# A graph network and expert layer on one core: two of a pair's eight low-part subtractions move from VectorE to GpSimd, and one rounding moves ahead

**Trace summary.** How to read it: one execution, slowest core, us unless ns; L and a number is a source line. 1 busy time by engine, 2 the same in 40 slices (tenths; PEclk the granted TensorE clock), 3 DMA queues, 4 the chain that set the end, 5 groups by cost and what they waited for, 6 DMA issues and landing times.

```text
span 637.1 us, 9373 instructions
## 1 busy us (share of the span) xinstructions
PE 579.9 (91%) x2900; PEld 455.4 (71%) x2900; DVE 533.8 (84%) x801; ACT 409.1 (64%) x582; POOL 246.3 (39%) x348
## 2 busy tenths in 40 slices
PE   2999999999899999999999958899978989889997
PEld 2877777778665555666787747897877777777875
DVE  5999869859899999997687897565569999999996
ACT  3863889976585555565465626334468788877883
POOL 4025888449938999057004215960000000000000
PEclk9999999999899999999999979799979999999999
DMA  8998133333300000067076039745567998999961
GB/s 301 333 338 304 66 133 133 133 133 132 133 2 1 2 1 1 1 225 252 1 281 247 1 113 328 253 131 171 159 191 239 321 316 281 311 307 317 311 218 67
DMA packets 58554, 114.41 MB, mean 180 GB/s; under 512 B 5605, under 2 KB 38757, under 8 KB 58506
## 3 DMA queue, kind: packets, MB, share of 16 engines
q1 hardware_dynamic: 57898, 112.96, 51.3%
q0 software_dynamic: 160, 0.66, 0.2%
q10 hardware_dynamic: 448, 0.20, 0.1%
HBM read 112.74 MB, written 1.05 MB: 179 GB/s over the span
## 4 chain that ended last, share of the span: by engine, by line
PE 44%; DVE 28%; ACT 9%; issue 9%; POOL 6%; DMA 2%; DVEq 1%; SPq 0%; ACTq 0%; POOLq 0%
DVE wlo L1753 14%; PE ps L1900 9%; PE ps L1902 8%; PE ps L1901 8%; ACT whi L1044 3%; PE ps L2133 3%; PE ps L2418 2%; POOL pen L723 2%; POOL oh_src L725 2%; ACT nf L901 2%; PE ps L1868 2%; ACT chunk_gap L896 2%; POOL pen L730 1%; DVE wlo L1194 1%; DVE ps L1381 1%
## 5 line engine op out<-in xcount | busy, mean ns | idle before, releaser
L1381 DVE SCALAR_TENSOR_TENSOR ps<-ps,xt 128x1024 f32<-128x1024 f32 x79 | 96.5, 1222 | 2.5 <-PE ps L1926 2.4
L838 ACT ACTIVATE whi<-raw 128x2048 fp32r<-128x2048 f32 x44 | 83.1, 1909 | 22.8 <-PE ps L2133 6.6
L1194 DVE TENSOR_TENSOR wlo<-raw,whi 128x2048 fp32r<-128x2048 f32 x39 | 88.5, 2290 | 8.6 <-ACT whi L838 8.2
L1753 DVE TENSOR_TENSOR wlo<-raw,whi 128x1536 fp32r<-128x1536 f32 x40 | 69.9, 1755 | 18.4 <-ACT whi L1044 18.2
L1900 PE MATMUL ps<-whi,nT 128*128 128x512 f32 (+1 forms) x200 | 79.6, 398 | 0.3 <-DVE wlo L1753 0.3
L1901 PE MATMUL ps<-whi,nT 128*128 128x512 f32 (+1 forms) x200 | 76.3, 381 | 0.0
L1902 PE MATMUL ps<-wlo,nT 128*128 128x512 f32 (+1 forms) x200 | 76.3, 381 | 0.0
L1924 PE MATMUL ps<-tab_src,ring 128*128 x146 | 64.9, 445 | 7.9 <-issue 4.5
L801 POOL COPY pick_twice<-pick 128x256 f32<-128x256 f32 (+1 forms) x18 | 9.5, 560 | 153.5 <-PE ps L1868 153.3
L1044 ACT ACTIVATE whi<-raw 128x1536 fp32r<-128x1536 f32 x40 | 59.0, 1484 | 12.9 <-PE ps L1902 8.7
L1926 PE MATMUL ps<-tab_dst,ring 128*128 x146 | 58.2, 399 | 0.0
(11 more groups left out here) (365 smaller groups left out, 1463.1 us busy)
## 6 DMA issues: line engine op xcount, KB each, us to landing
raw<-in_L_ffn_values_up_dram SPq DMA_DIRECT2D x102, 256.0 KB, 3.9
raw_third<-n_L_ffn_values_down_dram SPq DMA_DIRECT2D x54, 256.0 KB, 4.1
raw_fourth<-n_L_ffn_values_down_dram SPq DMA_DIRECT2D x48, 256.0 KB, 4.3
raw<-in_L_gnn_W_hh_dram SPq DMA_DIRECT2D x8, 1024.0 KB, 5.9
raw<-in_L_gnn_W_oo_dram SPq DMA_DIRECT2D x8, 1024.0 KB, 7.3
raw<-in_L_gnn_W_ho_dram SPq DMA_DIRECT2D x8, 1024.0 KB, 4.9
raw<-in_L_gnn_W_hn_dram SPq DMA_DIRECT2D x8, 1024.0 KB, 5.0
raw<-in_L_gnn_W_on_dram SPq DMA_DIRECT2D x8, 1024.0 KB, 5.6
```

What stands on the lines that cost most here:

```text
L838: nc.scalar.activation(half(whi, s, j, down), half(raw, s, j, down), ACT.Copy)\
L1194: nc.vector.tensor_tensor(half(wlo, s, j, down), half(raw, s, j, down), half(whi, s, j, down).bitcast(F32), ALU.subtract)\
L1381: nc.vector.scalar_tensor_tensor(out=bank(q, 2), in0=bank(q, 2), scalar=0.0, in1=wa_b[:], op0=ALU.max, op1=ALU.mult, accum_out=logit[:, i: ...
L1753: nc.vector.tensor_tensor(ring_half(wlo, n, j), ring_half(raw, n, j), ring_half(whi, n, j).bitcast(F32), ALU.subtract).then_inc(lo_ready[n ...
```

**Starting point.**

| what | value |
|---|---|
| median of 3 runs | 637.13 us (636.58 to 637.74) |
| span of the profiled execution | 637.1 us |
| PE busy | 579.9 us, 91% |
| DVE (VectorE) busy | 533.8 us, 84% |
| ACT (ScalarE) busy | 409.1 us, 64% |
| POOL (GpSimd) busy | 246.3 us, 39% |
| DVE wlo L1753 on the chain that ended last | 14% of the span |
| low parts of 128x1536 on DVE, the ones from raw | 40 of 1755 ns |
| low parts of 128x1536, from raw_third and raw_fourth | 20 of 1843 ns, 20 of 1753 ns |
| high parts of 128x1536 on ACT, from raw | 40 of 1484 ns |

**Task.**

```python
def _L0_ffn_ref(x, hasher_w, keys, values_down, values_up, scale):
    h = jnp.einsum('btd,pd->btp', x, hasher_w)
    sim = jnp.einsum('btp,np->btn', h, keys)
    vals, idx = jax.lax.top_k(sim, TOP_K)
    w = jax.nn.softmax(vals, axis=-1)
    out = jnp.zeros_like(x)
    for k in range(TOP_K):
        ik = idx[..., k]
        vd = values_down[ik]
        vu = values_up[ik]
        proj = jax.nn.silu(jnp.einsum('btd,btdp->btp', x, vd))
        o = jnp.einsum('btp,btpd->btd', proj, vu)
        out = out + o * w[..., k:k + 1]
    return x + out * scale
...
x = x + _L0_gnn_ref(_layernorm(x, axis=-1), ...)
x = x + _L0_ffn_ref(_layernorm(x, axis=-1)[None], ...)[0]
```

**Patch.** GpSimd forms the second half of the low part of each pair's second up unit, and that of the next pair's second down unit. Each waits for ScalarE's high part and, as the counter asks, for VectorE's first half of the same unit. GpSimd's copies of the picking matrices are issued in another order, two pairs ahead. ScalarE makes the second high half of the second up unit ahead of the activation instead of after the turned weights. On SyncE the up units use the registers loaded for the down units of the same experts instead of loading their own.

```diff
             sp.wait_ge(list_ready, 1)
+            twins_of = {}
             for n, (kind, k) in enumerate(units):
-                first = TWINS * k + (HOTS * TWINS if kind in ("down", "up") else 0)
-                twins = nc.values_load_multi_w_load_instructions(
-                    by_rank[0:1, first:first + TWINS], engines=[sp.engine], min_val=0, max_val=XT - 1,
...
+                tile = k + (HOTS if kind in ("down", "up") else 0)
+                if n in down_units:
+                    first = TWINS * tile
+                    twins_of[tile] = nc.values_load_multi_w_load_instructions(
+                        by_rank[0:1, first:first + TWINS], engines=[sp.engine], min_val=0, max_val=XT - 1,
...
+                twins = twins_of[tile]
@@ GpSimd
+            def pool_lo(n):
+
+                pool.wait_ge(hi_ready[n % 2], 2 * turn_of(n) + 2)
+                pool.wait_ge(lo_ready[n % 2], 2 * turn_of(n) + 1)
+                nc.gpsimd.tensor_tensor(ring_half(wlo, n, 1), ring_half(raw, n, 1), ring_half(whi, n, 1).bitcast(F32),
+                                        ALU.subtract).then_inc(lo_ready[n % 2], 1)
+
+            write_twice(0)
+            write_twice(1)
             for i in range(PAIRS):
-                write_twice(i)
+                if i + 2 < PAIRS:
+                    write_twice(i + 2)
+                if i:
+                    pool_lo(up_unit(i - 1, 1))
+                if i < PAIRS - 1 and len(sides(i + 1)) == 2:
+                    pool_lo(down_unit(i + 1, 1))
@@ ScalarE
                 if len(sides(i)) == 2:
                     send_across(i, 1)
+                ring_hi(up_unit(i - 1, 1), (1,))
                 cold_silu(i)
                 sum_hi_part(i - 1, 0, 0)
                 sum_hi_part(i - 1, 0, 1)
                 put_part(i)
                 cold_gT_hi(i)
-                ring_hi(up_unit(i - 1, 1), (1,))
@@ VectorE, first pair
                     ring_lo(nxt[1], (0,))
                     x_lo_part(1, 1)
-                    ring_lo(nxt[1], (1,))
                     x_lo_part(1, 2)
@@ VectorE, later pairs
                 cold_gT_lo(i)
-                ring_lo(up_unit(i - 1, 1), (1,))
...
                 for n in nxt[1:]:
-                    ring_lo(n)
+                    ring_lo(n, (0,))
```

More of the change, by code:

```diff
@@ L620, in _ @@
             sp.wait_ge(list_ready, 1)
+            twins_of = {}
             for n, (kind, k) in enumerate(units):
-                first = TWINS * k + (HOTS * TWINS if kind in ("down", "up") else 0)
-                twins = nc.values_load_multi_w_load_instructions(
-                    by_rank[0:1, first:first + TWINS], engines=[sp.engine], min_val=0, max_val=XT - 1,
-                    skip_runtime_bounds_check_because="a permutation of the pairs of experts, from counted comparisons")[1]
+                tile = k + (HOTS if kind in ("down", "up") else 0)
[3 more added lines that the diff above has]
+                        by_rank[0:1, first:first + TWINS], engines=[sp.engine], min_val=0, max_val=XT - 1,
+                        skip_runtime_bounds_check_because="a permutation of the pairs of experts, from counted comparisons")[1]
+                twins = twins_of[tile]
                 if n in (2, 3):
```

**Effect.** Slower: a run takes 3.0% more time than it did.

| | before | after |
|---|---|---|
| median | 637.43 us (636.58 to 638.05, 4 runs) | 657.58 us (655.17 to 659.02, 4 runs) |
| span of the profiled execution | 637.1 us | 653.5 us |
| ratio, with its 95% interval | | 1.0303 (1.0276 to 1.0330) |

The change made the kernel 20 us slower, outside the forecast range of 634 to 646.5 us.

The account below looks back on a forecast made before the run. The prediction took VectorE's queue, with a waiting stretch in each pair, to mostly set the end of the pair loop. Seven longer pairs (2 to 7 us) less about 0.6 us gave net +3.4 us: 640.5 us, range 634 to 646.5.

Parts of the forecast that it names:

- The direction: Whole kernel: slower by over 0.2%, chance 0.65; within 0.2%, chance 0.12; faster by over 0.2%, chance 0.23.
- GpSimd's half comes late for TensorE: Down tile's half, seven pairs: the saved 1.67 us turns into a wait, each pair 0.3 to 1.0 us longer, 2 to 7 us.
- GpSimd's speed: GpSimd's f32 work on 1024 columns takes 2.40 to 2.88 us, so an estimated 3.6 to 4.3 us for 1536 columns.
- the one that set VectorE's queue free: Down tile's half, in VectorE's run of three subtractions at 513.41: taking it away would save 1.67 us if nothing replaced it.
- The chain from it through half of TensorE's down product: Down half: 515.1 + 3.6 + 1.4 + 0.5 and some 0.3 us gives 520.9, up to 521.6, against 520.56 before.
- The end: Last pair: GpSimd's earlier half of an up tile may give back about 0.6 us.
- The register reuse: On SyncE: it lies ahead of that engine's waits and moves nothing.
- The up half's place: Up tile's half in each pair: it lay inside VectorE's waiting stretch, so taking it away shortens nothing.

**Why the prediction was wrong.**

The direction was right, the size not: 640.5 us was forecast, with 646.5 as the upper bound, and 657.58 us measured. The direction was partly luck: the kernel was to be slower because GpSimd's half comes late for TensorE, and it was slower because GpSimd held VectorE up, for which the forecast had no term.

**The main cause.** GpSimd's subtraction, which reads SBUF, keeps a VectorE instruction with two SBUF sources that begins behind it from running until it has ended. In the changed kernel GpSimd's 3.47 us subtraction began at 513.64 us, VectorE's next subtraction at 513.85 us, and that one took 4.87 instead of 1.75 us. With such subtractions on GpSimd whose result nobody needs, and all the work of the kernel left on VectorE, the time was 670.8 instead of 637.5 us; with three fills at the same places instead, as long together and reading no tensor, it was not measurably changed (639.1 against 638.2 us, ratio 1.001, 0.999 to 1.003). The Trainium skill, page "SBUF — State Buffer", section "Who interferes with whom", states that a VectorE instruction with two SBUF inputs contends with a GpSimd instruction that reads SBUF and not with one that only writes it. The runs agree on both halves of it: 3.2 us lost at a place with the subtraction, none with the fills. The trace of the kernel before had shown such a block: beside two GpSimd additions of 1024 columns, 4.76 us together, a VectorE subtraction took 3.49 us. The forecast took GpSimd's speed from those additions and did not look at what VectorE did beside them.

**The step that failed** is the one that set VectorE's queue free. The prediction took 1.67 us off it in each pair and let the rest of its instructions keep their lengths, so that it would merely wait for GpSimd's result. In fact the queue lost 3.20 us to the block, was spared 1.67 us and waited 0.36 us more for ScalarE, which makes 1.89 us in the pair from 500.23 us. The pairs show it: six of them, the second to the seventh, took 133.2 instead of 122.0 us, 1.87 us more each. With the down half alone on GpSimd the kernel took 648.8 us, 11.3 above the kernel before.

**The terms that held.** GpSimd's subtraction was put at 3.6 to 4.3 us and took 3.48, a little less. The chain from it through half of TensorE's down product and ScalarE's copy to VectorE's second addition was said to end 0.3 to 1.0 us beyond the old start of that addition. In the changed kernel the copy was ready 19.11 us after the start of the weighting, where the addition had begun 18.75 us after it before, so 0.4 us late. That lateness was real and was hidden behind the larger delay of VectorE: the addition began 20.65 us after the start of the weighting.

**The end was forecast with the wrong sign.** In the last pair GpSimd's half of an up tile, formed earlier, was to give back 0.6 us. In the last two pairs GpSimd starts beside the first of the weighting's two instructions, which read two SBUF tensors each, and ahead of the second: the two took 3.8 instead of 0.55 us. TensorE had no matmul for 3.8 us, and the granted clock of the next 5.5 us was 0.69 of full, a mean of the levels of 1.2 and 2.4 GHz, where the kernel before had 1.00. These two stretches cost 4.8 and 3.9 us. With the up half alone on GpSimd the kernel took 647.9 us; with GpSimd made to wait for the weighting in the last two pairs it took 637.8 us, the same as the kernel before. The Trainium skill, page "TensorE: Matmul & The Clock Gate", section "What's actually happening", says that the throttled clock is the default and that activity releases it; the trace agrees. In the kernel with the up half alone the granted clock was 0.50 in the 4.4 us behind the idle 3.8 us, and 1.00 from 615 us on, when TensorE had been busy for 9.35 of the last 9.4 us.

**The register reuse** was said to move nothing, and alone it gave 637.66 against 637.52 us, a ratio of 0.9998 (0.9985 to 1.0012). **The up half's place** in VectorE's idle time was read rightly too: with that half on GpSimd and the block avoided the time did not change.

The sum of the parts: 11.2 us in six pairs and 8.7 us behind them, 19.9 us in the two profiled executions, against 20.15 us between the medians.

What stays open: how much of the 8.7 us is the clock. The blocks of the weighting are 3.2 us each, so some 2 us are left for it, but it was not varied by itself.

**What to carry to other kernels.**

Before work with tensors in SBUF goes to GpSimd, list what VectorE will run in the same stretch: here an instruction with two SBUF sources that came behind GpSimd's subtraction stood still until that had ended, and those with a source in PSUM did not. The trace before the change can show it already: look for a VectorE row longer than the mean of its group beside a GpSimd row, as the 3.49 us among subtractions of 1.75 here. An offload then costs up to its own length on the very engine that it was meant to relieve, here 3.2 us to save 1.67. If it must be done, place it by a wait behind the two-source work, and look at what an added gap of TensorE does to the clock of what follows.

**What the runs showed of the hardware that I had not expected.**

- The block lasts until GpSimd's instruction ends: VectorE's subtraction of 1.75 us took 4.87 us beside GpSimd, and ended 1.61 us after GpSimd's.
- Whichever began first went on, and the other waited. VectorE's subtraction kept its 1.76 us when it had begun 0.05 us ahead of GpSimd's, and GpSimd's then took 4.32 us, against 2.75 us for the same instruction beside a VectorE copy out of PSUM.
- It depends on the sources: beside GpSimd's subtraction, `sum_lo` from PSUM and SBUF kept its 684 ns and the copy out of PSUM its 0.69 us, while the two instructions of the weighting, from SBUF alone, took 3.8 us instead of 0.55.
- GpSimd's fills, three of 1.38 us each, lengthened nothing: VectorE's subtraction stayed at 1752 ns.
- A block of 3.2 us became 6.7 us in one pair of the kernel with the up half alone, with the matmuls at a mean granted clock of 0.51 for the 9.4 us behind it. The fall of the clock was not varied by itself, so its share of the 6.7 us is argued, not shown.
